# Row-tiled head pairs, shared value strips and a sixteen-tick slot in a fused attention and expert-FFN block

**Trace summary.** The page is one execution under the profiler, slowest core; times in us unless marked ns, Lnnn a source line. Parts: engine busy times, 40 slices in busy tenths (PEclk is TensorE's granted clock), DMA queues, the critical chain, the costliest instruction groups (busy, mean ns, idle before and its releaser), DMA issues.

```text
span 342.6 us, 6517 instructions
## 1 busy us (share of the span) xinstructions
PE 279.1 (81%) x2446; PEld 157.1 (46%) x2446; DVE 221.0 (65%) x586; ACT 167.1 (49%) x332; POOL 99.3 (29%) x165
## 2 busy tenths in 40 slices
PE   2530879979999929999997998999989887879784
PEld 1310435534446524454655444565425545247673
DVE  6630899768886818967686695688530343655981
ACT  3400008656676615558555455655777105253462
POOL 5740304224172112324322222121423020002373
PEclk9955699999999969999999899999999999999998
DMA  5376034512107871010365101022233999000012
GB/s 157 58 76 76 6 60 52 73 17 55 30 2 104 101 116 58 6 65 0 64 92 105 32 3 33 0 95 95 66 121 106 273 372 231 3 2 0 2 47 77
DMA packets 22894, 25.10 MB, mean 73 GB/s; under 512 B 3072, under 2 KB 15696, under 8 KB 22864
## 3 DMA queue, kind: packets, MB, share of 16 engines
q1 hardware_dynamic: 22864, 24.70, 33.6%
HBM read 16.89 MB, written 1.05 MB: 52 GB/s over the span
## 4 chain that ended last, share of the span: by engine, by line
PE 47%; DVE 17%; DMA 9%; SPq 8%; issue 8%; ACT 6%; POOL 4%; POOLq 0%; DVEq 0%; ACTq 0%
DMA q_stack<-qp 9%; PE pv_bank L1051 9%; PE score_bank L994 8%; PE scoreT_bank L1031 7%; SPq L449 6%; DVE rowmax L1363 5%; PE score_bank L999 2%; SPq L440 2%; PE score_bank L1170 2%; POOL oT L704 2%; ACT probs L806 2%; DVE stats L1296 1%; PE area L1101 1%; PE area L1084 1%; PE area L958 1%
## 5 line engine op out<-in xcount | busy, mean ns | idle before, releaser
L806 ACT ACTIVATE probs<-scoreT_bank 128x512 f32<-128x512 f32 (+2 forms) x192 | 102.7, 561 | 68.9 <-PE scoreT_bank L1031 68.4
L1363 DVE TENSOR_REDUCE rowmax<-score_bank 128x1 f32<-128x512 f32 (+2 forms) x192 | 104.3, 572 | 41.7 <-PE score_bank L999 39.3
L994 PE MATMUL score_bank<-k_stack,q_stack 128*128 128x288 bf16 (+4 forms) x320 | 80.5, 296 | 25.0 <-issue 19.6
L602 POOL TENSOR_SCALAR_AFFINE_SELECT probs<-probs 128x512 f32<-128x512 f32 (+2 forms) x80 | 42.3, 550 | 107.0 <-ACT probs L806 107.0
L1031 PE MATMUL scoreT_bank<-q_stack,k_stack 128*128 128x160 bf16 (+4 forms) x320 | 69.7, 286 | 0.9 <-ACT probs L806 0.8
L994 PEld LDWEIGHTS score_bank<-k_stack,q_stack 128*128 128x128 bf16 x320 | 30.8, 100 | 66.3 <-DVE rowmax L1363 28.7
L999 PE MATMUL score_bank<-causal,identb 128*128 128x128 bf16 (+2 forms) x320 | 56.2, 213 | 0.0
L1051 PE MATMUL pv_bank<-probs,v_aug 128*9 128x512 f32 (+4 forms) x640 | 53.5, 407 | 0.3 <-issue 0.3
L1031 PEld LDWEIGHTS scoreT_bank<-q_stack,k_stack 128*128 128x128 bf16 x320 | 28.0, 98 | 21.6 <-ACT probs L806 7.1
L999 PEld LDWEIGHTS score_bank<-causal,identb 128*128 128x128 bf16 x320 | 29.9, 100 | 7.8 <-issue 4.2
L1356 DVE TENSOR_REDUCE rowmax<-score_bank 128x2 f32<-128x320 f32 x32 | 15.4, 482 | 4.5 <-PE score_bank L999 4.5
(11 more groups left out here) (265 smaller groups left out, 423.5 us busy)
## 6 DMA issues: line engine op xcount, KB each, us to landing
probs<-in_L_ffn_e_W SPq DMA_DIRECT2D x16, 256.0 KB, 8.2
k_stack<-kp SPq DMA_DIRECT2D x48, 68.0 KB
q_stack<-qp SPq DMA_DIRECT2D x24, 128.0 KB, 4.4
w_early<-in_L_ffn_e_W SPq DMA_DIRECT2D x12, 256.0 KB, 4.3
k_stack<-in_L_ffn_e_Wg SPq DMA_DIRECT2D x12, 256.0 KB, 3.1
x<-in_x SPq DMA_DIRECT2D x4, 256.0 KB, 3.4
q_stack<-in_L_ffn_e_Wg SPq DMA_DIRECT2D x4, 256.0 KB, 3.9
k_stack<-in_L_ffn_e_W SPq DMA_DIRECT2D x4, 256.0 KB, 4.2
```

The costliest lines, as they stand in the source:

```text
L602: ins = nc.gpsimd.affine_select(out=v, in_=v, compare_op=ALU.is_ge, fill=0.0, base=ahead, pattern=[[0, HG], [1, P - ahead]], channel_multi ...
L806: nc.scalar.activation(probs[group % 2][:, u, 0:cols], scoreT_bank[m % 2][:, 0:cols], ACT.Exp, scale=SCALE).then_inc(exp_done, 1)
L994: nc.tensor.matmul(bank[:, at:at + hi - lo], q[:, h // 2, P * t:P * (t + 1)], keys[:, h, lo:hi], start=first, stop=False, skip_group_check ...
L1363: nc.vector.tensor_reduce(m[:, tile, h % 2, h // 2:h // 2 + 1], bank[:, 0:cols], AX.X, ALU.max).then_inc(scores_reduced, 1)
```

**Timings so far.**

| what | us |
|---|---|
| median of 3 runs (lowest, highest) | 348.76 (344.95, 350.53) |
| profiled execution, span of its instructions | 342.6 |
| TensorE matmul busy | 279.1 (81%) |
| TensorE weight loads busy | 157.1 (46%) |
| VectorE busy | 221.0 (65%) |
| ScalarE busy | 167.1 (49%) |
| GpSimd busy | 99.3 (29%) |

**Task.**

```python
# x: [4, 512, 128], mem: [4, 32, 128]
h  = layernorm(x)
q  = h @ Wq;  k, v = split(concat(mem, h) @ Wkv)          # to 16 heads of 8
s  = q @ k.T * 8**-0.5;  s[j > i + 32] = -inf             # per head, 512 x 544
x  = x + (softmax(s) @ v) @ Wout + bout
h  = layernorm(x)
o  = slots + mha(slots, h, h)                             # dispatch: 16 slots read 512 tokens
y  = (silu(ln(o) @ W1 + b1) * silu(ln(o) @ Wg + bg)) @ W2 + b2    # 16 experts, one slot each
x  = x + mha(h, o + y, o + y)                             # combine: tokens read the 16 slots
```

**Modification.** Both stacks now hold a pair of heads: one head's rows on partitions 0 to 63, the other's on 64 to 127, and a score matmul contracts 64 rows, with one matmul for each half. S goes into pairs of PSUM banks, one bank for each head of the pair, and one VectorE reduction reads both banks. The causal bias is added with 64-row matmuls against a shifted identity. The transposed scores stay one unit per head, in a ring of three banks that they share with the projections and part of the finish. Two groups share `pv_bank`: each value strip is 18 columns wide (17 to 18 in use by the two groups, zeros in the other's), the product is cut into seven pieces in place of five, and `pv_bank` is copied out once every two groups. A slot has 16 ticks, scores run 31 ticks ahead of the exponentials, and each step has its own tick. The shift's split into two bfloat16 parts, two of the layer-norm applications and the scaling of the slot probabilities move from VectorE to GpSimd; the first stack's DMAs are issued from two queues, the DMAs of later ones one pair per two ticks; 16 W1 and 4 Wg matrices, before 12 W1, are loaded into room of their own during the loop.

```diff
-LEAD = 2
-TICKS = 14
-UNITS = 12
+TICKS = 16
+LEAD = 31
+UNITS = 6
+S_UNITS = 8
+ROWS = 64
+S_TICKS = (0, 2, 3, 6, 8, 11, 12, 14)
+E_TICKS = (0, 1, 2, 4, 4, 6, 7, 8, 10, 12, 12, 13)
-PV_TICKS = (3, 6, 10, 12, 13)
+PV_PIECES = [(20, 0, 0, 256), (21, 0, 256, 512), (26, 1, 96, 304), (26, 1, 304, 512), (28, 2, 224, 512), (28, 3, 352, 512), (28, 4, 480, 512)]
+SCORE_KINDS = [[(2, 0, 0, MEM + 3 * P)], [(3, 0, 0, SPLIT)], [(1, 0, 0, MEM + 2 * P)],
+               [(0, 0, 0, MEM + P), (3, MEM + P, SPLIT, KEYS)]]
+RING = 3
...
-        score_bank = [ps(f"score_bank{n}", [P, 512]) for n in range(3)]
-        scoreT_bank = [ps(f"scoreT_bank{n}", [P, 512]) for n in range(2)]
+        s_pair = [ps(f"s_pair{n}", [P, 2, 512]) for n in range(2)]
         pv_bank = ps("pv_bank", [P, 512])
-        area0 = ps("area0", [P, 512])
-        area1 = ps("area1", [P, 512])
+        ring = [ps(f"ring{n}", [P, 512]) for n in range(RING)]
...
-        k_stack = [sb(f"k_stack{n}", [P, H, KEYS], BF16) for n in range(2)]
-        v_aug = [sb(f"v_aug{n}", [P, KT, H, DH + 1]) for n in range(2)]
+        k_stack = [sb(f"k_stack{n}", [P, PAIRS, KEYS], BF16) for n in range(2)]
+        v_aug = [sb(f"v_aug{n}", [P, KT, VW]) for n in range(2)]
...
-                        sp.dma_start(q_stack[b % 2][2 * DH * t:2 * DH * (t + 1), :, :],
-                                     qp[:, part, :]).then_inc(q_stacked[b], 16)
...
-                            sp.dma_start(k_stack[b % 2][row:row + DH, g::2, :],
-                                         kp[64 * g:64 * (g + 1), part, :]).then_inc(k_stacked[b], 16)
+                sp.dma_start(q_stack[b % 2][t::ROWS // DH, :, :], qp[:, Q_TERMS[t], :]).then_inc(stacked[b], 16)
+                sp.dma_start(k_stack[b % 2][t::ROWS // DH, :, :], kp[:, K_TERMS[t], :]).then_inc(stacked[b], 16)
...
             def score_unit(group, k):
...
+                for m, (tile, at, lo, hi) in enumerate(SCORE_KINDS[kind]):
+                    for g in range(2):
+                        rows = slice(ROWS * g, ROWS * (g + 1))
+                        mm = nc.tensor.matmul(bank[:, g, at:at + hi - lo], q[rows, s, P * tile:P * (tile + 1)],
+                                              keys[rows, s, lo:hi], start=(m == 0), stop=(kind == 1),
+                                              skip_group_check=True)
+                    if kind != 1:
+                        diagonal_at = at + hi - lo - P
+                        for c in range(2):
+                            for g in range(2):
+                                rows = slice(ROWS * g, ROWS * (g + 1))
+                                first = ROWS + ROWS * (g - c)
+                                mm = nc.tensor.matmul(bank[:, g, diagonal_at + ROWS * c:diagonal_at + P],
+                                                      identw[rows, first:first + P],
+                                                      causal[rows, ROWS * g:ROWS * g + P - ROWS * c],
+                                                      start=False, stop=(c == 1), skip_group_check=True)
...
+            def scoreT_unit(group, u, g):
...
+                free(("E", group, u, g))
+                rows = slice(ROWS * g, ROWS * (g + 1))
+                for j in ((0,), (1,), (2, 3, 4))[jset]:
                     first_key, first_query = KEY_TILES[j]
...
+                    mm = nc.tensor.matmul(single_bank(("E", group, u, g))[:, AT[j]:AT[j] + COLS[j]],
+                                          keys[rows, s, first_key:first_key + P], q[rows, s, first_query:T],
+                                          start=(AT[j] == 0), stop=True, skip_group_check=True)
...
+            def pv_piece(group, j, first, last):
...
                 for hj in range(HG):
...
+                    window = VH * (HG * gl + hj) + (0 if gl % 2 else DH + 1)
+                    mm = nc.tensor.matmul(pv_bank[32 * hj:32 * hj + VH, first:last], v[:, j, window:window + VH],
+                                          pr[:, HG * min(j, 2) + hj, at:at + last - first],
+                                          start=(begin and gl % 2 == 0), stop=(j == KT - 1), skip_group_check=True)
...
             def reduce_unit(group, k):
...
+                if kind == KINDS - 1:
+                    nc.vector.tensor_reduce(m[:, 0:NT + 2:NT + 1, :, p].rearrange("p i g -> p g i"),
+                                            bank[:, :, 0:2 * (KEYS - SPLIT)].rearrange("p g (i n) -> p g i n", i=2),
+                                            AX.X, ALU.max, negate=True).then_inc(scores_reduced, 1)
                 else:
...
+                    nc.vector.tensor_reduce(m[:, MAX_AT[kind], :, p], bank[:, :, 0:hi - lo], AX.X, ALU.max,
+                                            negate=True).then_inc(scores_reduced, 1)
...
+            for tau in range(-LEAD, END):
+                slot, tick = divmod(tau, TICKS)
+                if shift_step(tau, SHIFT_TURN) is not None:
+                    shift_rows(shift_step(tau, SHIFT_TURN))
...
+                group, units = score_step(tau)
+                for k in units:
+                    score_unit(group, k)
+                for m in range(2 * UNITS):
+                    if 0 <= slot < NGROUPS and tick == E_TICKS[m]:
+                        scoreT_unit(slot, m // 2, m % 2)
...
+                for after, j, first, last in PV_PIECES:
+                    if value_step(tau, after) is not None:
+                        pv_piece(value_step(tau, after), j, first, last)
```

More of the change, by code:

```diff
@@ L121, in finish_uses @@
[L121 to L131, removed]
+SPLIT = P * (NT - 1)
+SCORE_KINDS = [[(2, 0, 0, MEM + 3 * P)], [(3, 0, 0, SPLIT)], [(1, 0, 0, MEM + 2 * P)],
+               [(0, 0, 0, MEM + P), (3, MEM + P, SPLIT, KEYS)]]
@@ new lines, with score_step, shift_step, value_step @@
+KINDS = len(SCORE_KINDS)
+assert KEYS - SPLIT == MEM + P
+MAX_AT = [2, NT, 1]
+def score_step(tau):
+    group, k = divmod(tau + LEAD, TICKS)
+    return (group, [n for n in range(S_UNITS) if S_TICKS[n] == k]) if 0 <= group < NGROUPS else (None, [])
+def shift_step(tau, after):
+    group, k = divmod(tau + LEAD - S_TICKS[S_UNITS - 1] - after, TICKS)
+    return group if k == 0 and 0 <= group < NGROUPS else None
+def value_step(tau, after):
+    group, k = divmod(tau - after, TICKS)
+    return group if k == 0 and 0 <= group < NGROUPS else None
@@ new lines, in projection_steps, with finish_step, finish_uses @@
+def projection_steps(tau):
+    steps = []
+    for b in range(1, B):
+        n = tau - PERIOD * b - A_FIRST
+        if 0 <= n < A_END:
+            steps.append((b, n))
+    return steps
+def finish_step(tau):
+    at = tau - PERIOD - TICKS
+    return (at // PERIOD, at % PERIOD) if at >= 0 and at // PERIOD < B - 1 else (None, -1)
+def finish_uses(b, n):
+    pairs, singles = [], []
+    for at, what in ((P_TOK, "tok"), (P_OUT, "out"), (P_PV, "pv")):
+        if n == at:
+            pairs.append((b, what))
+    for at, what in ((P_ATT, "att"), (P_T, "xn2T")):
+        if n == at:
+            singles.append((b, what))
+    if n in P_SD:
+        singles.append((b, "sd", P_SD.index(n)))
+    for at, what in ((P_VD, "vd"), (P_QC, "qc")):
+        if n == at:
+            singles.append((b, what))
+    if n in P_PT:
+        singles.append((b, "pT", P_PT.index(n)))
+    return pairs, singles
@@ new lines, in held @@
+def held(name):
+    if name[0] == "E":
+        return 1.0
+    return {"q": 5, "k": 5, "sd": 5}.get(name[1], 3.8)
+def count_uses():
+    pairs, singles = [], {"ctxT": -80, "kmem": -72, (0, "xnT"): -64, (0, "q"): -56}
+    singles.update({(1, what): -48 + at for at, what in ((A_T, "xnT"), (A_Q, "q")) if at < A_EARLY})
+    for tau in range(-LEAD, END + P_END):
+        if shift_step(tau, SHIFT_TURN) is not None:
+            pairs.append(("shift", shift_step(tau, SHIFT_TURN)))
+        for b, n in projection_steps(tau):
+            if n == A_VLAST:
+                pairs.append((b, "vlast"))
+        b, n = finish_step(tau) if tau < END else (B - 1, tau - END)
+        pairs += finish_uses(b, n)[0]
+        group, units = score_step(tau)
+        pairs += [("S", group, k) for k in units]
+        slot, tick = divmod(tau, TICKS)
+        if 0 <= slot < NGROUPS:
+            singles.update({("E", slot, m // 2, m % 2): tau for m in range(2 * UNITS) if E_TICKS[m] == tick})
+        if tau in SLOT_QUERY_USES:
+            singles[SLOT_QUERY_USES[tau]] = tau
+        for bb, nn in projection_steps(tau):
+            if nn in (A_T, A_Q, A_K, A_V):
+                singles[bb, {A_T: "xnT", A_Q: "q", A_K: "k", A_V: "v"}[nn]] = tau
+        singles.update({name: tau for name in finish_uses(b, n)[1]})
+    ring, before, user, free = {}, {}, [None] * RING, [-100.0] * RING
+    for name, tau in singles.items():
+        n = free.index(min(free))
+        assert free[n] <= tau + HELD_OVER, (name, tau)
+        ring[name], before[name], user[n], free[n] = n, user[n], name, tau + held(name)
+    singles = [name for name in singles if name[0] != "E"]
```

(161 more changed lines are left out.)

999 lines of the change are left out of this document (452 added, 547 removed).

**Outcome.** Faster: a run takes 15.7% less time than it did.

The changed kernel takes 293.38 us (median of 4 runs, 293.02 to 294.99) against 349.58 us before: ratio 0.843, 95% interval 0.837 to 0.850. The profiled execution's span is 291.5 us; its own time was 293.44 us. Some executions of one kernel take over 1.5% longer than its fastest, at a lower granted clock; times of the experiments and differences between them are from the others alone, and of these the kernel before has medians of 347.0 and 347.1 us beside the experiments.

A forecast was written before the change was run, and what follows sets the result against it. The prediction took the loop over 16 groups, bound by TensorE's streamed score columns, to bound the kernel. It summed 348.8 - 22 (overlap) - 14 (stacking DMAs) - 3 (expert weights) = 310 us, range 285 to 336.

The forecast's parts named there:

- Neighbouring matmuls overlap, saving 2.5 us per group, of which 22 us reach the end: Loop's score matmuls: two heads on row halves overlap fully, saving 40 us over 16 groups; 22 of 32 us net let through.
- Splitting the first stack over two queues and starting the later ones earlier recovers 14 us: Stacking DMAs in the chain: two stalls of 10.9 and 11.6 us, of which about 14 us should be recovered.
- More value instructions and changes of tiling mode give back 8 us: TensorE in the loop: eight more value instructions and tiling-mode changes cost perhaps 0.5 us per group, 8 us.
- VectorE is next: Row maxima in the loop, 6.5 us per group: VectorE limits next, so 22 of 32 us reach the end.
- Earlier expert weights give 3 us at the end: Kernel's end: loading expert weights earlier saves 3 us.
- The way to slower, a falling granted clock: Loop: thinned TensorE work and in-order waits leave gaps, clock falls, kernel ends near 360 us; chance of slower 0.09.

**Why the time came out at 293 us, and where the prediction was right and wrong.**

The main cause, with the largest part of the gain: the stacking DMAs write rows that lie apart on the partitions, where before they wrote adjacent rows. With this order of rows alone put into the kernel before the change, and nothing else, it took 322.5 us in place of 347.1, which is 24.6 of some 55 us (22.3 of 51.1 by the profiled spans). A 128 KB stacking DMA then landed in 2.4 us in place of 4.4, the first scores started at 25.7 us in place of 34.8, and TensorE's idle time in the loop fell from 19.0 to 9.0 us. The rest came from TensorE: with the value product cut and placed as before, in five runs per group and not three, the changed kernel took 310.4 us (17.0 more, of which 12.0 lie in the loop); with 128-row scores 306.8 us (13.4 more); with the moved work back on VectorE 297.3 us (4.0 more); with the first stack from one queue 294.8 us (about 1 more). Over whole runs these parts make more than the 55 us. Over ten groups of the loop they nearly add: the kernel before with its rows spread took 133.8 us for them and the changed kernel 112.6, and of these 21.2 us row tiling is 9.6, the placing of the values 7.3 and the work off VectorE 3.1 when each is taken away.

- The prediction was 310 us, faster, with a range of 285 to 336. Direction and range held; the size was short by 17 us, some 30% of the gain. That it came so near is in part luck: the largest cause is not among its terms, and its errors went both ways.
- "Neighbouring matmuls overlap, saving 2.5 us per group, of which 22 us reach the end." The mechanism was right: two 416-column matmuls took 0.18 us, and 0.35 with all 128 rows. The size was too high. In TensorE's time the overlap saved 25.7 us of scores and transposed scores in place of 40, and with 128-row scores the kernel took 13.4 us longer in place of 22: row tiling also made the other work 5.3 us longer, and left TensorE idle for 16.0 us of the loop in place of 8.9.
- "Splitting the first stack over two queues and starting the later ones earlier recovers 14 us." This step failed in its cause, and its size was too low. The second queue was worth about 1 us; the order of rows alone brought 24.6 us to the kernel before, with the same queue, the same number of DMAs and, for the first stack, the same times of issue. The prediction read the stalls of 10.9 and 11.6 us in the chain (there was a third, of 8.0), and the diff shows the new rows of the stack, but it did not ask why those DMAs landed slowly.
- "More value instructions and changes of tiling mode give back 8 us." Right in kind, wrong in sign. A change of the weights tile's shape took TensorE some 0.09 us, and row tiling brought 67 new changes between 64-row scores and 128-row work. But the seven pieces stand in three runs per group and not in five, so all changes in the loop fell from 185 to 167, and the value product took 43.3 us of TensorE's time in place of 48.7. The prediction counted instructions and not how often the kind of work changes.
- "VectorE is next." Right in kind: TensorE waits 7.3 us for the main line of row maxima after the change, 10.0 us with the work put back, and the end moved 4.0 us for 15.6 us of work. It bounds little.
- "Earlier expert weights give 3 us at the end." No gain shows: behind the last value matmul the kernel takes 75.8 us, where it took 74.0, with the granted clock at 0.5 for 5.5 us of it in place of 2.2. No run takes the earlier loading away.
- The way to slower, a falling granted clock, didn't come: the mean was 0.944 after and 0.947 before, and 1.00 from 75 to 200 us.

What stays open: no run puts adjacent rows back into the changed kernel, where the later DMAs are issued earlier and could hide some of their slowness; and no run takes away the 16-tick schedule, the one reduction over two heads or the shared `pv_bank`, which the sums above leave little room for but don't exclude.

**What to carry to other kernels.**

When a trace shows a wait for DMAs inside SBUF, look at which partitions they write before changing queues or issue order: here rows of the same bytes, spread 6 apart in place of adjacent, took 24.6 us off a 347 us kernel. On a busy TensorE, keep matmuls with one shape of weights together: each change of shape took some 0.09 us, and three runs of the value product per group in place of five were worth 7.3 us over ten groups, not far from the 9.6 us of row tiling. A saving on one engine's work is worth what the next wait leaves of it: 25.7 us less of score work moved the end by 13.4 us.

**What the runs showed of the hardware that was not expected.**

Matmuls on the two halves of the rows overlap even where they are not neighbours in the program: with each half's score and bias matmuls put one half after the other, both 416-column score matmuls still started within 0.19 us and ahead of the bias matmuls of either half, so their starts do not follow the program's order, and the kernel took 294.8 and 296.8 us, close to the 293.4 of the interleaved order.

A DMA of 128 KB within SBUF took 4.4 us to land when its 16 destination rows were adjacent, and 2.4 us when they lay 6 partitions apart.

A change of the weights tile's shape between two matmuls cost TensorE some 0.09 us, and a change of data type alone nothing that shows: a 512-column bfloat16 matmul took 0.309 us to the next start ahead of weights of 8 or 9 columns in either type, and 0.216 us ahead of float32 weights of the same 128x128 shape.
